# First-turn loads reordered, channel 0's filter rows copied to 16 places in DRAM, and one step of the filter networks moved to ScalarE, in a separable two-stage convolution

## The diff under test

SyncE issues the loads of `x_side` of units 0 and 1 before the filter rows are stored, and the other first-turn loads in a new order (`load_t`, `load_x` and `load_side` interleaved). The two filter rows of channel 0 are also stored in 16 copies, 50,240 elements apart, and the first two `t_stage` tiles are read from them, 8 partitions from each copy. In the networks, `turns = angle / 2pi` becomes a ScalarE operation, and the two roundings become one VectorE operation, so that three VectorE steps follow instead of four. In `product` the `lo` term comes second, and the first product waits apart for `t_hi`, `t_lo` and `t_raw` of channel 0. `WARM_LAYER` stays as it was.

```diff
--- before.py
+++ after.py
@@ -20,8 +20,12 @@
 ROUND = 1.5 * 2.0 ** 23
 PI_INSIDE = 3.1415925
 
+
+COPIES = 16
+COPY_PITCH = 50240
+
 LAYERS = 3
-STEPS = 5
+STEPS = 3
 WARM_START = 5
 WARM_LAYER = (6, 8, 8, 30)
 
@@ -52,6 +56,7 @@
     GROW = S + P
     TURNED = [c for c in range(TURN) if KINDS[c] == "T"]
 
+    gfirst = nc.dram_tensor("first_filters_reversed", (COPIES, COPY_PITCH), F32, kind="Internal").ap()
     grev = nc.dram_tensor("filters_reversed", (P, GROW), F32, kind="Internal").ap()
 
     with ExitStack() as ctx:
@@ -101,17 +106,21 @@
         nets_landed = sem("nets_landed")
         tables_landed = sem("tables_landed")
         mlp_product = sem("mlp_product")
+        mlp_angle = sem("mlp_angle")
+        mlp_turns = sem("mlp_turns")
         mlp_step = sem("mlp_step")
         mlp_reduced = sem("mlp_reduced")
         mlp_sine = sem("mlp_sine")
         rows_ready = sem("rows_ready")
         rows_stored = sem("rows_stored")
+        first_rows_stored = [sem(f"first_rows_stored{f}") for f in range(2)]
         x_landed = [sem(f"x_landed{q}") for q in range(PAIRS)]
         side_landed = [sem(f"side_landed{q}") for q in range(2 * len(TURNED))]
         t_landed = [sem(f"t_landed{c}") for c in range(TURN)]
         t_first_landed = sem("t_first_landed")
         y_stored = [sem(f"y_stored{q}") for q in range(PAIRS)]
         first_hi = sem("first_hi")
+        first_raw = sem("first_raw")
         first_split = sem("first_split")
         t_hi_done = sem("t_hi_done")
         t_raw_done = sem("t_raw_done")
@@ -162,20 +171,37 @@
             sp.dma_start(bias_bc[:, :], bias.partition_broadcast(P)).then_inc(tables_landed, 16)
             for q in range(PAIRS // 2):
                 load_x(0, q)
+            load_side(0, 0)
+            load_side(0, 1)
             sp.wait_ge(rows_ready, 3)
+            for f in range(2):
+                row = grow[C * f:C * f + 1, :]
+                src = bass.AP(row.tensor, row.offset, [row.ap[0], [0, COPIES], [1, GROW]])
+                dst = bass.AP(gfirst.tensor, f * GROW, [[COPY_PITCH, COPIES], [1, GROW]])
+                sp.dma_start(dst, src).then_inc(first_rows_stored[f], 16)
             sp.dma_start(grev, grow[:, :]).then_inc(rows_stored, 16)
+
+            def first_windows(f):
+                group = P // COPIES
+                return bass.AP(gfirst.tensor, f * GROW, [[COPY_PITCH + group, COPIES], [1, group], [1, S]])
+
+            sp.wait_ge(first_rows_stored[0], 16)
+            sp.dma_start(t_stage[:, 0, 0, :], first_windows(0)).then_inc(t_first_landed, 16)
+            sp.wait_ge(first_rows_stored[1], 16)
+            sp.dma_start(t_stage[:, 0, 1, :], first_windows(1)).then_inc(t_landed[0], 16)
             sp.wait_ge(rows_stored, 16)
-            first = bass.AP(grev.tensor, 0, [[1, P], [1, S]])
-            sp.dma_start(t_stage[:, 0, 0, :], first).then_inc(t_first_landed, 16)
-            second = bass.AP(grev.tensor, C * GROW, [[1, P], [1, S]])
-            sp.dma_start(t_stage[:, 0, 1, :], second).then_inc(t_landed[0], 16)
-            for c in range(1, TURN):
-                load_t(0, c)
-            for q in range(PAIRS // 2, PAIRS):
-                load_x(0, q)
-            for q in range(PAIRS):
-                if q // 2 in TURNED:
-                    load_side(0, q)
+            load_t(0, 1)
+            load_x(0, 4)
+            load_t(0, 2)
+            load_side(0, 2)
+            load_x(0, 5)
+            load_side(0, 3)
+            load_t(0, 3)
+            load_x(0, 6)
+            load_side(0, 4)
+            load_x(0, 7)
+            for q in range(5, PAIRS):
+                load_side(0, q)
 
             def iteration(i, last):
                 for q in range(PAIRS):
@@ -219,10 +245,14 @@
                     mm.then_inc(mlp_product, 1)
                 warm_up(WARM_LAYER[l])
 
-            def product(ps, hi, lo, raw, c, f):
+            def product(ps, hi, lo, raw, c, f, first=False):
                 pe.matmul(ps, hi, t_hi[:, c, f, :], start=True, stop=False)
+                pe.matmul(ps, lo, t_hi[:, c, f, :], start=False, stop=False)
+                if first:
+                    pe.wait_ge(first_split, 1)
                 pe.matmul(ps, hi, t_lo[:, c, f, :], start=False, stop=False)
-                pe.matmul(ps, lo, t_hi[:, c, f, :], start=False, stop=False)
+                if first:
+                    pe.wait_ge(first_raw, 1)
                 return pe.matmul(ps[:, 0:H], raw, t_raw[:, c, f, :], start=False, stop=True)
 
             def stage1(i, pair, first=False):
@@ -230,7 +260,7 @@
                 s, c = q % 2, q // 2
                 pe.wait_ge(x_split, PAIRS * i + pair + 1)
                 if first:
-                    pe.wait_ge(first_split, 1)
+                    pe.wait_ge(first_hi, 1)
                 elif q % 2 == 0:
                     pe.wait_ge(t_split, TURN * i + pair // 2 + 1)
                     pe.wait_ge(t_raw_done, TURN * i + pair // 2 + 1)
@@ -238,7 +268,7 @@
                     for jc in range(2):
                         j = slice(jc * P, jc * P + P)
                         mm = product(psz[:, s, a, jc, :], x_hi[:, s, a, j], x_lo[:, s, a, j],
-                                     x_raw[:, q, a, 1, j], c, 0)
+                                     x_raw[:, q, a, 1, j], c, 0, first and a == 0 and jc == 0)
                     mm.then_inc(z_product, 1)
 
             def stage2_data(i, q):
@@ -286,6 +316,9 @@
         @block.scalar
         def _(act):
             for l in range(LAYERS):
+                for h, t in enumerate(spans):
+                    act.wait_ge(mlp_angle, 2 * l + h + 1)
+                    nc.scalar.mul(turns[:, t], angle[:, t], 1.0 / TWO_PI).then_inc(mlp_turns, 1)
                 for h, t in enumerate(spans):
                     act.wait_ge(mlp_reduced, 2 * l + h + 1)
                     nc.scalar.activation(hidden[:, t], reduced[:, t], ACT.Sin).then_inc(mlp_sine, 1)
@@ -316,7 +349,7 @@
             split_x(0, 1)
             act.wait_ge(t_first_landed, 16)
             nc.scalar.copy(t_hi[:, 0, 0, :], t_stage[:, 0, 0, :]).then_inc(first_hi, 1)
-            nc.scalar.copy(t_raw[:, 0, 0, :], t_stage[:, 0, 0, H:S]).then_inc(first_hi, 1)
+            nc.scalar.copy(t_raw[:, 0, 0, :], t_stage[:, 0, 0, H:S]).then_inc(first_raw, 1)
             act.wait_ge(t_landed[0], 16)
             nc.scalar.copy(t_hi[:, 0, 1, :], t_stage[:, 0, 1, :]).then_inc(t_hi_done, 1)
             nc.scalar.copy(t_raw[:, 0, 1, :], t_stage[:, 0, 1, H:S]).then_inc(t_raw_done, 1)
@@ -350,27 +383,23 @@
                 for h, t in enumerate(spans):
                     dve.wait_ge(mlp_product, 2 * l + h + 1)
                     nc.vector.tensor_scalar(angle[:, t], layer_product(l, h), cols[:, l:l + 1],
-                                            cols[:, LAYERS:LAYERS + 1], ALU.add, ALU.mult).then_inc(mlp_step, 1)
+                                            cols[:, LAYERS:LAYERS + 1], ALU.add, ALU.mult).then_inc(mlp_angle, 1)
+                for h, t in enumerate(spans):
+                    dve.wait_ge(mlp_turns, 2 * l + h + 1)
+                    nc.vector.tensor_scalar(whole[:, t], turns[:, t], ROUND, ROUND,
+                                            ALU.add, ALU.subtract).then_inc(mlp_step, 1)
                 for h, t in enumerate(spans):
                     dve.wait_ge(mlp_step, after(l, 0, h))
-                    nc.vector.tensor_scalar(turns[:, t], angle[:, t], 1.0 / TWO_PI, ROUND,
-                                            ALU.mult, ALU.add).then_inc(mlp_step, 1)
-                for h, t in enumerate(spans):
-                    dve.wait_ge(mlp_step, after(l, 1, h))
-                    nc.vector.tensor_scalar(whole[:, t], turns[:, t], ROUND, None,
-                                            ALU.subtract).then_inc(mlp_step, 1)
-                for h, t in enumerate(spans):
-                    dve.wait_ge(mlp_step, after(l, 2, h))
                     nc.vector.scalar_tensor_tensor(out=partly[:, t], in0=whole[:, t], scalar=-PI_A,
                                                    in1=angle[:, t], op0=ALU.mult,
                                                    op1=ALU.add).then_inc(mlp_step, 1)
                 for h, t in enumerate(spans):
-                    dve.wait_ge(mlp_step, after(l, 3, h))
+                    dve.wait_ge(mlp_step, after(l, 1, h))
                     nc.vector.scalar_tensor_tensor(out=nearly[:, t], in0=whole[:, t], scalar=-PI_B,
                                                    in1=partly[:, t], op0=ALU.mult,
                                                    op1=ALU.add).then_inc(mlp_step, 1)
                 for h, t in enumerate(spans):
-                    dve.wait_ge(mlp_step, after(l, 4, h))
+                    dve.wait_ge(mlp_step, after(l, 2, h))
                     nc.vector.tensor_scalar(reduced[:, t], nearly[:, t], PI_INSIDE, -PI_INSIDE,
                                             ALU.min, ALU.max).then_inc(mlp_reduced, 1)
```

(2 more changed lines are left out.)

## The computation

```python
def _implicit_filter(z, w1, b1, w2, b2, w3, b3, wo, freq, t, deltas):
    h = jnp.sin(freq * (z @ w1 + b1))
    h = jnp.sin(freq * (h @ w2 + b2))
    h = jnp.sin(freq * (h @ w3 + b3))
    h = h @ wo
    decay = jnp.exp(-t * jnp.abs(deltas))
    return h * decay
...
hx = _implicit_filter(z, Xw1, Xb1, Xw2, Xb2, Xw3, Xb3, Xwo, Xfreq, t, deltas)
hy = _implicit_filter(z, Yw1, Yb1, Yw2, Yb2, Yw3, Yb3, Ywo, Yfreq, t, deltas)
k = jnp.transpose(jnp.einsum('ijk,imk->ijmk', hx, hy)[0], (2, 0, 1))
fft_size = 2 * L
k_f = jnp.fft.rfft2(k, s=(fft_size, fft_size)) / fft_size
u_f = jnp.fft.rfft2(x.astype(jnp.float32), s=(fft_size, fft_size))
y = jnp.fft.irfft2(u_f * k_f, s=(fft_size, fft_size))[..., :L, :L]
out = y + x * bias[:, None, None]
```

## Baseline

| what | value |
|---|---|
| time, median of 3 (lowest to highest) | 594.71 us (594.7 to 595.11) |
| profiled execution: its own time, span | 594.82 us, 593.0 us |
| busy, share of the span: PE / VectorE / ScalarE | 98% / 80% / 46% |
| chain that ended last: PE / DMA / the queue's issues | 94% / 2% / 1% |
| moved by DMA, mean rate | 218.86 MB, 369 GB/s |
| slices of 14.8 us, GB/s, the first six | 170, 255, 411, 407, 390, 395 |
| VectorE in each network layer, two ops each: `turns`, then `whole`, on the chain | 0.27 us + 0.27 us |
| ScalarE copy of 128x128 (`t_raw`, L319) | 0.29 us |

### One profiled run, no edit

The page is one execution under the profiler, slowest core; times in us unless marked ns, Lnnn a source line. Parts: engine busy times, 40 slices in busy tenths (PEclk is TensorE's granted clock), DMA queues, the critical chain, the costliest instruction groups (busy, mean ns, idle before and its releaser), DMA issues.

```text
span 593.0 us, 11738 instructions
## 1 busy us (share of the span) xinstructions
PE 582.2 (98%) x3800; PEld 521.9 (88%) x3801; DVE 474.6 (80%) x745; ACT 272.1 (46%) x521; POOL 0.2 (0%) x4
## 2 busy tenths in 40 slices
PE   8979999999999999999999999999999999999997
PEld 3769999999999999999999999999999999999996
DVE  5368888888888888888888888888888888888885
ACT  2325445444444554544544544444455454454451
POOL 0000000000000000000000000000000000000000
PEclk9989999999999999999999999999999999999999
DMA  4899999999999999999999999999999999999933
GB/s 170 255 411 407 390 395 378 391 391 391 384 398 383 385 385 392 379 397 392 393 378 395 382 385 398 384 390 385 382 385 397 396 386 386 389 382 388 407 160 142
DMA packets 73304, 218.86 MB, mean 369 GB/s; under 512 B 7376, under 2 KB 24016, under 8 KB 73296
## 3 DMA queue, kind: packets, MB, share of 16 engines
q1 hardware_dynamic: 73296, 218.76, 97.0%
HBM read 151.42 MB, written 67.31 MB: 369 GB/s over the span
## 4 chain that ended last, share of the span: by engine, by line
PE 94%; DMA 2%; SPq 1%; DVE 1%; issue 0%; ACT 0%; DVEq 0%
PE psz L226 19%; PE psy L261 15%; PE psy L263 15%; PE psy L262 15%; PE psz L225 10%; PE psz L223 10%; PE psz L224 10%; DMA x_side<-x_turned_dram 2%; SPq L143 1%; PE psy L204 1%; PE psz L217 0%; DMA filters_reversed<-grow 0%; DVE angle L352 0%; SPq L158 0%; DVE y_out L421 0%
## 5 line engine op out<-in xcount | busy, mean ns | idle before, releaser
L313 ACT CAST z_hi<-psz 128x512 fp32r<-128x512 f32 x256 | 150.2, 587 | 297.5 <-PE psz L226 297.5
L404 DVE TENSOR_TENSOR z_lo<-psz,z_hi 128x512 fp32r<-128x512 f32 x256 | 176.5, 690 | 82.3 <-ACT z_hi L313 82.2
L421 DVE SCALAR_TENSOR_TENSOR y_out<-x_side,bias_bc,psy 128x512 f32<-128x512 f32 x256 | 190.1, 743 | 21.6 <-DMA x_side<-x_turned_dram 6.8
L226 PE MATMUL psz<-t_raw,x_raw 128*128 128x128 f32 x1024 | 197.3, 274 | 0.0
L223 PE MATMUL psz<-t_hi,x_hi 128*128 128x256 f32 x512 | 176.0, 344 | 4.4 <-DVE x_lo L391 4.0
L261 PE MATMUL psy<-z_hi,t_hi 128*128 128x512 f32 x384 | 162.5, 423 | 0.0
L226 PEld LDWEIGHTS psz<-t_raw,x_raw 128*128 128x128 f32 x1024 | 159.3, 191 | 0.0
L263 PE MATMUL psy<-z_lo,t_hi 128*128 128x512 f32 x384 | 150.8, 393 | 0.0
L262 PE MATMUL psy<-z_hi,t_lo 128*128 128x512 f32 x384 | 150.1, 391 | 0.0
L225 PE MATMUL psz<-t_hi,x_lo 128*128 128x256 f32 x512 | 145.2, 284 | 0.0
L224 PE MATMUL psz<-t_lo,x_hi 128*128 128x256 f32 x512 | 144.4, 282 | 0.0
(11 more groups left out here) (27 smaller groups left out, 40.4 us busy)
## 6 DMA issues: line engine op xcount, KB each, us to landing
x_raw<-x_dram SPq DMA_DIRECT2D x128, 512.0 KB, 8.0
x_side<-x_turned_dram SPq DMA_DIRECT2D x128, 512.0 KB, 8.8
out_dram<-y_out SPq DMA_DIRECT2D x128, 512.0 KB, 7.2
t_stage<-filters_reversed SPq DMA_DIRECT2D x63, 256.0 KB, 8.5
nets<-networks SPq DMA_DIRECT2D x1, 258.0 KB, 2.7
t_stage<-filters_reversed SPq DMA_DIRECT2D x2, 128.0 KB, 3.7
filters_reversed<-grow SPq DMA_DIRECT2D x1, 192.0 KB, 1.9
decay_sb<-decay SPq DMA_DIRECT2D x1, 128.0 KB, 2.3
```

The costliest lines, as they stand in the source:

```text
L226: return pe.matmul(ps[:, 0:H], raw, t_raw[:, c, f, :], start=False, stop=True)
L313: nc.scalar.copy(z_hi[:, s, :, a, :], psz[:, s, a, :, :]).then_inc(z_hi_done, 1)
L404: nc.vector.tensor_tensor(z_lo[:, s, :, a, :], psz[:, s, a, :, :], z_hi[:, s, :, a, :].bitcast(F32), ALU.subtract).then_inc(z_lo_done, 1)
L421: nc.vector.scalar_tensor_tensor(out=y_out[:, q, a, :, :], in0=x_side[:, side_slot(q), a, :, :], scalar=scale, in1=psy[:, s, a, :, :], op0 ...
```

## On the chip

New time over old: 0.9899, so faster.

The changed kernel took 589.14 us (median of 5; 588.8 to 589.89) against 594.71 us (median of 5; 594.42 to 595.42): ratio 0.9899, 95% interval 0.9887 to 0.9911. That is 5.6 us less; 588.5 was forecast.

The account below looks back on a forecast made before the run. The prediction took TensorE, busy for 98% of the span, to bound the kernel, with only gaps in the first 42 us to win: 594.7 - 5.8 (large gap and slow clock) - 0.4 (first start) = 588.5 us, range 587.6 to 590.6.

Parts of the forecast that it names:

- TensorE's gap of 4.1 us: Between stage 2 of unit 1 (31.96 us) and TensorE's restart (36.07): claimed idle behind VectorE's `x_side` wait, expected to go.
- the slow clock: TensorE's turn behind the 4.1 us gap: 6.07 us against 4.40 ahead of it, 1.7 us more, expected to go.
- The first start: First real matmul, waiting for `t_lo` behind 30 idle matmuls: copies and finer waits can win 0.44 us, no more.
- The networks: Network layers: two VectorE steps become one, a ScalarE step comes between; about nothing, 0.3 us either way over three layers.
- the 6.2 forecast: Total gain ahead of the steady state: 5.8 us from the large gap and its slow clock, 0.4 from the first start.
- The steady state: Behind the first turn: same matmuls and bytes, each load six units (26 us) before its use, no new wait expected.
- the way to be slower: Later loads land late from a nearly full queue: three gaps of 2 to 3 us, about 596 us; slower had chance 0.03.

## Afterwards

### Why the prediction was right, and what it left out

**The main cause.** The kernel got faster because the `x_side` loads of units 0 and 1 no longer come last: VectorE's wait of 6.78 us for the first of them is gone, and with it TensorE's gap of 4.1 us and the slow clock behind it. The forecast said the same: TensorE bounds the kernel and only gaps in the first 42 us can be won; VectorE waits 6.8 us for the first `x_side` load, which costs TensorE 4.1 us idle and 1.7 us of slow clock, and moving that load ahead wins 5.8 us. Shown: the kernel before with only the `x_side` loads of units 0 and 1 moved ahead of the row store took 589.51 us against 595.1, and the way from the last network matmul to unit 4 fell from 29.02 to 23.16 us, by 5.86. The changed kernel with the old load order put back took 598.35 us and had the wait again. The interleaved order of the other loads isn't needed for it, since the two loads alone leave no gap.

**The first start.** The forecast gave the copies and the finer waits 0.44 us and no more, bounded by the idle matmuls. This was right in kind and too tight as a bound: in the changed kernel the real matmuls follow the idle ones without a wait, and the first starts 6.88 us behind the last network matmul instead of 7.68, 0.80 us sooner. The bound took the 6.65 us of the idle matmuls' row as time that nothing can start in, but the first real matmul of the changed kernel starts 6.29 us behind the first idle one (20.34 - 14.05). The way to unit 4 shows 0.62 us for everything beside the two early loads (23.16 to 22.54), where an execution has no gap at 27 us; 0.29 of it came with the copies (22.83 without them).

**The networks.** The forecast called the ScalarE step neutral, within 0.3 us. It lies in that bound but costs: 0.13 us in the first layer and 0.06 in each of the others, 0.25 us. It counted VectorE's step against ScalarE's, and missed the table: the changed kernel has a second `ACT_TABLE_LOAD` of 1.28 us, behind the multiply and ahead of the first sine. Most of it hides behind VectorE's steps. None stands in the second and third layer, where the same multiply and sine alternate. The Trainium skill, page "ScalarE: Activation LUTs", section "Table sets: the hidden batching unit", says that cheap functions such as copy and identity appear in every set. The later layers agree if the multiply counts as such a function; the first layer still paid a second load, though one had been loaded ahead of the multiply (at 0.74 us). Why that table was chosen isn't shown. The same page's "What ACT_TABLE_LOAD costs" gives about 1283 ns, and the trace agrees (1.28 us); its further 1380 ns of drain doesn't show on either side of this load: the multiplies ended at 5.48 us, the load began at 5.50, and the sine started at 6.79, 0.01 us behind it.

**What it left out: the price of the copies.** The sum gave them 0.44 us to win and nothing to lose. They add stores of 1.2 us of issue time ahead of the main store, so channel 1's filter load goes out at 18.39 us instead of 16.92 in the kernel before, 1.1 us later behind the last network matmul. In the changed kernel the queue moved 160 GB/s at 20 to 25 us in one trace and 187 in another; without the copies 280. With the old load order the kernel took 598.35 us with the copies and 596.68 without, and `x_side` landed 3.0 us later behind the last network matmul with copies than without (23.66 against 20.65, one trace each). In the new order the delay meets channel 1's load, which now has `x` loads close behind it. With copies and the new order, ScalarE waits for that tile in all three traces, 0.55 to 2.17 us; with copies and the old order, or without copies, it doesn't wait. Some executions get the tile in time for TensorE and some not: one trace of the changed kernel has a TensorE gap of 0.83 us at 27 us, another none, and unit 4 differs by 1.09 us between them. So the sum of the trace without the gap is 5.86 us for the two early loads and 0.62 for the rest, less 0.31 for a later last network matmul (13.43 against 13.12 us): 6.17 us, close to the 6.2 forecast. The trace with the gap has 5.06 us. The median change, 5.6 us, lies between them, but since the last network matmul also moves from execution to execution (13.12 to 13.98 us), the 0.6 us that are missing can't be divided further. Without the copies the changed kernel took 589.22 us, with them 589.14 and 589.08: no help or harm to the median is shown.

**The steady state.** The forecast expected no new wait behind the first turn, and named late loads there as the way to be slower. (Its price for that, 596 us, is 588.5 plus three gaps of 2.5 us; the slow clock behind them, which it names as well, isn't in it.) From unit 4 to the end all eight traces take 546.99 to 547.02 us, though the changed kernel reaches unit 4 about 5 to 6 us sooner: its queue carried 416 GB/s at 60 to 100 us where that of the kernel before carried 390, and 388 against 389 at 200 to 400 us. So TensorE alone sets that stretch.

**The slow clock.** The 1.7 us came from one execution. In 13 runs the kernel before took 592.7 to 596.4 us: a mean granted clock over the span of 1.000 goes with 592.7 to 592.8 us, 0.999 with 593.3, 0.996 to 0.997 with 594.2 to 594.9 us, 0.994 with 595.5 to 596.4 us. In nine other runs 0.997 goes with 594.2 to 595.9 us and 0.994 with 596.3, so the groups touch (a part of this is the scatter of the start, 0.9 us in the traces). The unit behind the gap took 6.07 us in the kernel before, 6.93 us in the changed kernel with the old load order, and 7.18 us in the same without copies, against 4.40 undisturbed. So the slow clock behind the gap costs from nothing to about 3 us, an estimate from these times and rows, and the profiled execution lay in the middle: 1.7 us fits the median partly by luck. The lower end is inferred from the times at 1.000; no trace shows such an execution.

### What to carry to other kernels

Walk along the first turn of a deep prefetch and ask of every in-order engine which load it meets first, not which data the bounding engine needs; one late operand of a VectorE epilogue held TensorE for 4 us, and two loads moved into an idle stretch of the queue won 5.9 us of the way to unit 4. A transfer that is made faster by extra stores delays all that is queued behind it: look for the next operand that this makes late. For effects under 1 us compare marks within the traces (here the last network matmul, unit 4 and the last operation), since the start of an execution moves by as much.

### What the runs showed of the hardware

**The first window reads are slow, and less so from 16 places.** The first two filter tiles (128 KB each, 1 KB for each partition, each window 4 bytes on from the last) landed a median 3.7 us after their issue from one place, and 2.6 us from 16 places; the changed kernel without the copies took 4.0 us, its second trace with them 2.5. And the queue crawls behind them: in the changed kernel 0.13 MB moved from 20 to 22 us, while the same two microseconds of the kernel before moved 0.60 MB, in both nearly all in packets under 2 KB. The DMA view of the two stretches, the changed kernel first:

```profile
DMA packets 131, 0.13 MB, mean 67 GB/s; under 512 B 1, under 2 KB 131, under 8 KB 131
```

```profile
DMA packets 614, 0.60 MB, mean 302 GB/s; under 512 B 36, under 2 KB 610, under 8 KB 614
```

In both kernels the slow phase follows the first reads of `filters_reversed`. In the kernel before these are issued from 16.1 us, and the queue moved 43 GB/s at 16 to 18 us, 119 at 18 to 20, 302 at 20 to 22 and 208 at 22 to 24. In the changed kernel they are issued from 18.4 us, and it moved 67 GB/s at 20 to 22 us, 172 at 22 to 24 and 319 at 24 to 26. Since the same kind of reads later moved 302 GB/s, overlap of the windows alone isn't shown to be the cause, and why the phase ends was not tried.

**The first idle matmuls run at half pace, for a time that differs by execution.** Five of them take 2.3 us at the start, eight take 1.90 us at 7.7 us; the windows view gives 1.00 as granted clock for both. The rows of the changed kernel:

```profile
1.19 2.32 PE L230 MATMUL psy<-idle 128*128 128x512 bf16 x5 [1.19 <-DVE idle L373]
...
4.61 1.71 PE L230 MATMUL psy<-idle 128*128 128x512 bf16 x6
...
7.74 1.90 PE L230 MATMUL psy<-idle 128*128 128x512 bf16 x8
```

The six in the middle took 1.71 us here, 2.19 in the second trace of the same kernel, 2.43 in the kernel before, 2.61 with the old load order in the changed kernel, and 2.74 in the four others. At 2.74 us they end behind the first sine and push the second layer's matmuls back by 0.1 to 0.3 us, and these take 0.69 to 1.12 us instead of 0.65. This is a part of the scatter of the last network matmul, which starts at 13.12 to 13.98 us. The Trainium skill, page "TensorE: Matmul & The Clock Gate", section "Part 1: The HAM clock gate (the "warmup" mystery)", says that the moment at which the clock goes from its lower to its upper level varies between runs of one kernel. The granted clock shows no change here (1.00 throughout), but the pace agrees: the same six matmuls took 1.71 and 2.19 us in the two traces of the changed kernel.
